# Column halves for the filling products, and the filling split in two within a pair of groups

### What is the reference?

```python
def attn(data, qkv_w, qkv_b, out_w, out_b):
    qkv = jnp.einsum('btc,oc->bto', data, qkv_w) + qkv_b
    q, k, v = heads(jnp.split(qkv, 3, axis=2))
    att = jnp.einsum('bhqd,bhkd->bhqk', q, k) / 8
    att = jax.nn.softmax(jnp.where(causal, att, -jnp.inf), axis=-1)
    out = jnp.einsum('bhqk,bhkd->bhqd', att, v)
    return jnp.einsum('btc,oc->bto', merge_heads(out), out_w) + out_b
def ffn(x, U1, V1, b1, U2, V2, b2):
    H = jax.nn.gelu(x @ U1 @ V1 + b1, approximate=True)
    return H @ U2 @ V2 + b2
x = layernorm(x + attn(x, ...))
x = layernorm(x + ffn(x, ...))
```

### What was edited?

In `merge`, the pieces of filling of a pair of groups are cut in two. The first half, followed by the evictions that are due (`settle`), stands between the values and the scores of b, the second half behind them; the low half and the sum of a stand ahead of the second half, the sum of b behind it. In `pe_fill`, every product of a filling tile is made as two matmuls of 64 output columns each, to partitions 0 to 63 and 64 to 127 of the bank, by the new `mm3h`. The other products keep `mm3`.

```diff
--- before.py
+++ after.py
@@ -308,24 +308,24 @@
             if a > 0:
                 self.value(a - 2)
                 self.value(a - 1)
+            upto = len(rest) * (n + 1) // pairs
+            part = rest[done:upto]
+            done = upto
+            half = len(part) // 2
+            for f in part[:half]:
+                f()
+                self.step()
+            self.settle()
             self.put("qk", b)
             if i == 4 * g + 2:
                 self.q_free = max(self.q_free, u + 1 + Q_SLOTS)
             self.put("p", a)
-            upto = len(rest) * (n + 1) // pairs
-            part = rest[done:upto]
-            done = upto
+            self.put("s", a)
             self.step()
-            for k, f in enumerate(part):
-                if k == len(part) // 3:
-                    self.put("s", a)
-                if k == 2 * len(part) // 3:
-                    self.put_sum(b)
+            for f in part[half:]:
                 f()
                 self.step()
-            if not part:
-                self.put("s", a)
-                self.put_sum(b)
+            self.put_sum(b)
         if stage == 7:
             self.value(gs[-2])
             self.value(gs[-1])
@@ -760,6 +760,16 @@
         e.matmul(out, lh, rl, start=False, stop=False)
         return e.matmul(out, ll, rh, start=False, stop=stop)
 
+    def mm3h(self, e, out, lh, ll, rh, rl, start, stop):
+        halves = (slice(0, 64), slice(64, 128))
+        for c in halves:
+            e.matmul(out[c], lh[:, c], rh, start=start, stop=False)
+        for c in halves:
+            e.matmul(out[c], lh[:, c], rl, start=False, stop=False)
+        for c in halves:
+            last = e.matmul(out[c], ll[:, c], rh, start=False, stop=stop)
+        return last
+
     def pe(self, e):
         w, s = self.w, self.s
         for it in w.items:
@@ -833,7 +843,7 @@
                 a, b = wt[:, ch, :, 128 * i:128 * i + 128], xb[:, ch]
                 if kind == "v":
                     a, b = xb[:, ch, :, 128 * i:128 * i + 128], wt[:, ch]
-                last = self.mm3(e, bank, a[:, 0], a[:, 1], b[:, 0], b[:, 1], start=(ch == 0), stop=(ch == 7))
+                last = self.mm3h(e, bank, a[:, 0], a[:, 1], b[:, 0], b[:, 1], start=(ch == 0), stop=(ch == 7))
         elif key[0] == "o":
             ti, dk = key[1], key[2]
             if k == 0 and dk == 0:
```

### Where does the old version spend its time?

The page is one execution under the profiler, slowest core; times in us unless marked ns, Lnnn a source line. Parts: engine busy times, 40 slices in busy tenths (PEclk is TensorE's granted clock), DMA queues, the critical chain, the costliest instruction groups (busy, mean ns, idle before and its releaser), DMA issues.

```text
span 2535.6 us, 39708 instructions; the slowest of 8 cores (2503.1 to 2535.6 us)
## 1 busy us (share of the span) xinstructions
PE 2311.0 (91%) x14212; PEld 1001.0 (39%) x14440; DVE 1576.6 (62%) x1461; ACT 986.0 (39%) x1238; POOL 122.9 (5%) x108
## 2 busy tenths in 40 slices
PE   4799999999999999899999999599889779999996
PEld 1344444444434333444444444243333333434432
DVE  3226577688778888455666777588787462333343
ACT  3324354465545455333443444344334122222211
POOL 0000000000000000000000000011010110011021
PEclk8899999999999999999999999799999899999998
DMA  7755473364344230525324322443221350010021
GB/s 199 204 196 176 146 257 101 105 228 154 120 149 140 79 105 26 191 88 167 117 89 141 129 80 67 154 138 95 80 68 45 105 170 28 1 67 34 34 67 50
DMA packets 181983, 291.07 MB, mean 115 GB/s; under 512 B 42912, under 2 KB 121888, under 8 KB 178720
## 3 DMA queue, kind: packets, MB, share of 16 engines
q1 hardware_dynamic: 181792, 288.52, 35.1%
HBM read 196.21 MB, written 92.27 MB: 114 GB/s over the span
## 4 chain that ended last, share of the span: by engine, by line
PE 77%; DMA 7%; issue 5%; DVE 5%; ACT 2%; POOL 2%; SPq 1%; DVEq 0%; ACTq 0%; POOLq 0%
PE S L877 13%; PE F L760 9%; PE F L761 9%; PE F L759 8%; PE O L903 7%; PE O L910 7%; PE O L760 5%; PE O L761 5%; PE O L759 5%; PE S L761 3%; PE S L759 3%; PE S L760 3%; DMA arA<-x_scr 2%; DMA stg<-x_fullT 2%; DMA stg<-qkv_wT 2%
## 5 line engine op out<-in xcount | busy, mean ns | idle before, releaser
L1085 ACT ACTIVATE arB<-S,mneg 128x1024 f32<-128x1024 f32 (+6 forms) x640 | 583.2, 964 | 552.8 <-PE S L877 317.1
L760 PE MATMUL F<-arA 128*128 128x512 bf16 x1080 | 419.2, 388 | 53.5 <-issue 16.0
L877 PE MATMUL S<-arB 64*128 64x512 bf16 (+7 forms) x3840 | 414.2, 345 | 22.3 <-ACT arB L1085 10.5
L759 PE MATMUL F<-arA 128*128 128x512 bf16 x971 | 376.5, 388 | 51.0 <-DVE arA L1112 33.7
L761 PE MATMUL F<-arA 128*128 128x512 bf16 x1079 | 418.4, 388 | 0.4
L1203 DVE TENSOR_TENSOR wsum<-wsum,arB 128x2048 f32<-128x2048 f32 x144 | 329.1, 2286 | 7.1 <-ACT arB L1085 1.4
L1217 DVE TENSOR_TENSOR arB<-arB 128x2048 bf16<-128x2048 f32 x96 | 219.8, 2290 | 129.4 <-ACT arB L1085 126.3
L877 PEld LDWEIGHTS S<-arB 64*128 64x128 bf16 x3840 | 150.1, 95 | 301.2 <-issue 204.4
L903 PE MATMUL O<-arB 128*64 128x512 f32 (+4 forms) x1280 | 241.6, 499 | 0.0
L760 PE MATMUL O<-arA 128*128 128x512 bf16 x510 | 197.0, 386 | 31.6 <-DVE arA L1168 17.2
L1279 DVE TENSOR_TENSOR arA<-arA 128x512 bf16<-128x512 f32 x128 | 90.6, 710 | 216.5 <-ACT arA L1010 207.3
(11 more groups left out here) (114 smaller groups left out, 2233.8 us busy)
## 6 DMA issues: line engine op xcount, KB each, us to landing
arB<-ks_scr SPq DMA_DIRECT2D x80, 512.0 KB, 4.4
arB<-vs_scr SPq DMA_DIRECT2D x80, 512.0 KB, 5.5
xs_scr<-arA SPq DMA_DIRECT2D x12, 2048.0 KB, 11.5
arA<-xs_scr SPq DMA_DIRECT2D x12, 2048.0 KB, 9.3
stg<-x_fullT SPq DMA_DIRECT2D x32, 512.0 KB, 5.7
ks_scr<-arA SPq DMA_DIRECT2D x64, 256.0 KB, 2.6
vs_scr<-arA SPq DMA_DIRECT2D x64, 256.0 KB, 3.0
stg<-qkv_wT SPq DMA_DIRECT2D x24, 512.0 KB, 5.3
```

What stands on the lines that cost most here:

```text
L759: e.matmul(out, lh, rh, start=start, stop=False)
L760: e.matmul(out, lh, rl, start=False, stop=False)
L877: last = e.matmul(self.S[par][:, h, q0:512], kt[hp, a], qt[hp, b, q0:512], start=(a + b == 0), stop=(a == 1 and d < 0))
L1085: e.activation(out=self.p32[G % P_SLOTS][:, par, :, q0:512], in_=self.S[par][:, :, q0:512], func=AF.Exp, bias=self.mneg[:, u:u + 1], scale ...
```

### How long did it take before?

| what | before |
|---|---|
| time, median of 3 runs | 2525.92 us (2523.35 to 2620.24) |
| the profiled execution | 2537.47 us; span of its slowest core 2535.6 us |
| spans of the 8 cores | 2503.1 to 2535.6 us, granted clock 0.965 to 0.972 |
| TensorE matmuls busy | 2311.0 us, 91%, 14212 instructions |
| weight loads busy | 1001.0 us, 39%, 14440 instructions |
| VectorE / ScalarE busy | 1576.6 us, 62% / 986.0 us, 39% |
| chain that ended last | TensorE 77%, DMA 7%, issue 5%, VectorE 5% |
| filling matmul, 128x128 by 512 columns, mean | 388 ns busy |

### Did it help?

Slower: a run takes 0.93% more time than it did.

The changed kernel takes 2548.82 us, the kernel before in the same comparison 2524.64 us: 1.0093 times as long, 95% interval 1.0076 to 1.011. The profiled execution took 2550.54 us.

What follows compares the result with a forecast made beforehand. TensorE was taken to bound the kernel where the change acts. 2526 + 0 (halves) + 7 (blocks) - 8 (waits) + 2 (low halves and sums) = 2527 us, set to 2524 for evictions; range 2496 to 2562 us.

Steps and rivals of the forecast that it cites:

- The halves cost nothing: Filling matmuls, 4800 becoming 9600 of half width: two halves run side by side, a pair costing one full matmul, 0 us.
- The extra block, 7 us: Split filling, one more TensorE block per pair of groups: 0.09 us each, 160 pairs, at most 14 us, half counted.
- The waits, minus 8 plus 2 us: Second scores stop waiting for the first group's exponentials, about 8 us less; later low halves and sums on VectorE, 2 us more.
- The last 3 us of the forecast: Second scores leave more time for evictions, taking the sum from 2527 to 2524 us.

### Why was the prediction wrong?

The forecast was 2524 us, no change, from 2496 to 2562 us and 0.81 for within 2%. The measured 2548.82 us lies in that range and within 2%, but the kernel got 0.93% slower (0.76 to 1.1), clear of the noise, where no change had been forecast. That it was not slower still is partly luck: the last of the eight stages of the attention part became 7.8 us quicker, and the sum had no term for that.

Below, a and b are the first and the second group of a pair, and the filling is the projection work put between the blocks of attention in stages 0 to 6.

**What decided it.** The main cause of the loss lies where a unit of attention (two heads by 512 queries) has just ended, which is so in 31 of the 160 pairs of groups. There the first piece of the filling now runs ahead of the small product that sums the softmax's denominators. Tiles and small products take three PSUM banks in turn. Where that piece begins a tile, the tile and the product have changed places in the turn, and once in each of the seven stages 0 to 6 the next tile gets the bank of the tile just finished. TensorE then waits 1.8 to 2.7 us until that tile is evicted: 7 waits, 16.9 us. With the old order put back in those 31 pairs alone, these waits vanished and stages 0 to 6 took 1439.7 us instead of 1459.2; the new order had cost 27.0 us there. So 19.5 of 27.0 us are shown. On the whole attention part the gain was only 11.7 us, as the last stage gave back 7.8 us, and the mean of the cores won back 8 of the 20 us lost (2524 to 2526 us, after 2532 to 2533). No run changed the turn of the banks and left the filling where it was. That the turn is the reason, and not a slower eviction, is read from the traces: with the change the tile's eviction ended 2.5 to 2.9 us after the next product began in six of the seven stages, and in the kernel before 2.5 to 6.0 us after it, when nothing waited for it. A 3.36 us reciprocal ahead of the eviction delays it in some stages. But in stage 6 it had ended 5.0 us before that product began, and the wait was still 2.2 us.

**The halves cost nothing: right.** The prediction read from the value products that two halves run side by side. A pair starts every 0.216 us. With the halves alone the kernel took 0.9988 times before (0.9948 to 1.0028). Loading 64 columns of weights took 112 ns on average, where 128 columns had taken 99; it stays hidden behind the matmuls. The Trainium skill ("TensorEngine Tiling (Array Packing)", Restrictions and Gotchas) says that column tiling excludes the fast weight load; the 112 against 99 ns agree with it, though no run here shows the reason.

**The extra block, 7 us: small, as counted, but by another mechanism.** The prediction charged every further change of block and took the halves as neutral. In fact halves behind the values make one change cheaper: 1.72 us from the start of the float32 values to the filling, and 1.81 us with full-width products. With the new order and full-width products the mean of the cores was 39 us above before, with halves 20 us. Of these 19 us the change of form that is saved would make up 0.09 times 160 = 14 us, an estimate. The Trainium skill ("TensorEngine Tiling (Array Packing)", Tiling Modes, Key Properties) says that a change of the tiling mode drains the array while a change of tile alone does not; the trace agrees, as the float32 values and the halves share the form 128 by 64. Apart from the waits, stages 0 to 6 took 1404.0 us with the change and 1401.0 us in the old order with halves: 3 us for the extra blocks of 128 pairs, where 7 had been counted for 160.

**The waits, minus 8 plus 2 us: this step failed.** It said that the scores would stop waiting for exponentials, and that the later low halves and sums cost 2 us. The waits in stages 0 to 6 rose from 31.3 us (old order, halves) to 55.1 us. The low halves and sums were sized about right: TensorE waited 3.1 us more for them. But the scores' waits did not fall, they rose from 9.5 to 13.0 us. The splits of staged inputs that come due in the first half of the filling now stand ahead of the exponentials of b in ScalarE's queue, and when such a split waits for its transfer, TensorE waits too. The longest of these waits, core 5 of the changed kernel:

```profile
334.30 1.06 ACT L1050 ACTIVATE arA<-stg 128x1024 bf16<-128x1024 f32 x1 [11.21 <-DMA stg<-x_fullT]
335.26 2.10 ACT L1095 ACTIVATE arB<-S,mneg 128x1024 f32<-128x1024 f32 x2
336.50 2.74 PE L887 MATMUL S<-arB 64*128 64x512 bf16 x12 [7.75 <-ACT arB L1095]
```

With these splits put behind the second scores the scores' waits of the whole span halved, from 13.5 to 6.5 us, and the stages took 4 us less. But with the old order put back where a unit ends, the same edit changed neither the stages (1785.5 against 1785.2 us) nor these waits (13.2 against 12.6 us in stages 0 to 6), so the splits are not a separate cause of a fixed size. The last 3 us of the forecast, taken off because the second scores would leave more time for evictions, went the wrong way too: the 16.9 us are waits for evictions. And the item that decided, the order in which banks are opened, was not in the sum at all. It can be read in the diff: the first half runs its piece before the first `step()`, where the old order ran a `step()` and only then a piece, and the denominators' product comes out of `step()`.

**A first theory that fell: evictions behind a sum.** After the result the low halves of the evictions were taken to be late because they stood behind the sum of b on VectorE. With the evictions put ahead of that sum, the stages took 6 us more, and 14.5 of 16.9 us of waits stayed.

**Left open.** 7.5 us in stages 0 to 6, and why the last stage is 7.8 us quicker with the new order at unit ends than with the old: TensorE's waits for the operands that VectorE splits and transposes are 12.5 us there instead of 22.0 us, those for reciprocals 7.6 us instead of 3.4 us, all waits together 3.7 us less, and no run took that apart. Also untested: the new order with one `step()` ahead of the first half of the filling. The slowest core lies 7 to 18 us above the mean of the cores in undisturbed executions, and which core it is changes from one to the next.

### What carries over to other kernels?

When work is moved in a list that several in-order engines share, write down the order in which it takes its rotating buffers, and not only the order of the work: one piece moved ahead of one small product turned a bank that had been free for long into the one just filled. Price such a move by how long a tile's eviction takes (here 2.5 to 6.6 us until its bank was free), and by what now stands ahead of an urgent item in each queue, such as a split that waits for a transfer. Put products of the same tile form next to each other: here two 64-column halves cost the same as one full matmul, and behind 64-column work they saved the change of form, 0.09 us each time.

### What did the runs show of the hardware?

The granted clock is not the same on all cores of a die. With halves in the old order, cores 2 and 3 ran from 80 to 190 us at 0.78 to 0.81 and reached the attention part at 189 to 191 us; cores 0 and 1 of the same die had 0.97 and 0.92 at 80 us and then 1.00, and reached it at 172 and 176 us. Here core 2 and then core 0 (time in us, PE busy with its count, granted clock, DMA share, GB/s):

```profile
80.00:120.00 40.00, 40.00 (x296) 0.78 0.59 190
120.00:160.00 40.00, 40.00 (x308) 0.81 0.45 145
```

```profile
80.00:120.00 40.00, 40.00 (x362) 0.97 0.74 206
120.00:160.00 40.00, 40.00 (x373) 1.00 0.49 156
```

The same happens in some executions at the start of the part behind attention: with the old order at unit ends core 6 had 0.83 and 0.78 from 1960 to 2160 us, where core 4 had 0.86 and 0.95, and that part took it 594 us, and cores 0 to 5 562 to 569 us. It moves a time by about 20 us, as much as the whole effect of this change.
